# First attention of a fused transformer kernel: side work of a group's second half moved to other steps

## The chip, the cores and the metric

The kernel runs on one core of a Trainium2 chip. The metric is the time of one execution on the device, in microseconds (us); the median of several executions counts.

## The reference

The kernel computes six residual stages on `x` of 4 x 1024 tokens with 128 features: a mixture of experts, an attention (16 heads of 8 features, causal), the same mixture again, a feed-forward layer with quantised weights and activations, a second attention and the feed-forward layer again. The change touches the first attention alone:

```python
qkv = x @ Wqkv.T
q, k, v = map(merge_heads, jnp.split(qkv, 3, axis=-1))      # 4 x 16 heads x 1024 x 8
dots = jnp.einsum('bhid,bhjd->bhij', q, k) * dh ** -0.5
dots = jnp.where(causal_mask, -jnp.inf, dots)
attn = jax.nn.softmax(dots, axis=-1)
out = jnp.einsum('bhij,bhjd->bhid', attn, v)
return out.transpose(0, 2, 1, 3).reshape(b, t, d) @ Wout.T + bout
```

## The kernel before

Each engine runs a program of its own, written out by hand, and semaphores order them. `attention0_stage` works in 16 groups: a group is one of 4 sequences and 4 of the 16 heads. Its loop `main(G)` stands in the programs of TensorE, ScalarE and VectorE, with the same 20 steps in each. While group G is worked off, scores of group G+1 are made for its row maxima, and queries and keys of group G+2 are projected.

In step e of `main(G)` TensorE issues, in this order:

- `max_unit(G + 1, e)` (L1698, and L1702 for the mask where the unit lies on the diagonal, in steps 0, 1, 3, 5, 8, 11, 15 and 19): scores of group G+1, which VectorE reduces to maxima (L1966);
- the side work that this step has, if any: `turn_maximum` (L1710, L1712), `project` (three matmuls, L1648) or `turn_output` (L1745; `turn_batch`, L1751, in steps 7 and 8 of every fourth group). All side work writes the one tile `pX`;
- `values` (L1738), in steps 5 to 8, 10, 12, 14, 16 and 18 of the same group, and in steps 0, 1 and 2 for the group before;
- `exp_unit(G, e)` (L1724): scores of group G, transposed, which ScalarE exponentiates (L1881).

The score tiles are three, `pS[0]` to `pS[2]`, and uses of them go round in the order maximum, exponential, maximum, exponential. `buffer_free` makes each use wait until the use three places before has been read: by VectorE's reduction if that was a maximum, by ScalarE's exponential if it was one.

ScalarE's program has, ahead of the exponential of a step, what belongs to the side work of the step: `keep_high` behind a projection (L1859) and `keep_maximum` (L1863); `keep_output` (L1868) stands in steps 3 and 9. VectorE's program has `split` (L1955) in the step behind a projection and `output` (L1985, L1990) in the step behind `turn_output`, ahead of that step's reduction. SP's queue copies keys (L1604) once a group's third split is done and the queries' halves (L1613) once `keep_maximum` is done.

The steps of the side work are constants, which all three programs read (L1574 to L1576): `AT_M1`, `AT_O1`, `AT_FIN`, `AT_O0`, `AT_M0` for the turns and `AT_PROJECT` for the four projections. Projections are made for groups 0 to 13 of the loop (`further`), the maximum of the next group for 0 to 14 (`more`).

Of the kernel before, what the change touches and what calls it, by code (L numbers as in the profile page):

```python
# [67 lines left out]
def need(engine, sem, n):  # L68

    if not isinstance(n, int) or n > 0:  # L70
        engine.wait_ge(sem, n)
# [1412 lines left out]
def attention0_stage(nc, C, name, Wt):  # L1484
# [9 lines left out]
    with Scope(nc, name) as s:  # L1494
# [76 lines left out]

        AT_M1, AT_O1, AT_FIN, AT_O0, AT_M0 = 2, 5, (7, 8), 11, 15  # L1574
        Q_LOW, K_LOW, K_HIGH, Q_HIGH = 2, 0, 1, 3
        AT_PROJECT = (3, 9, 13, 17)  # L1576
        ORDER = (Q_LOW, K_LOW, K_HIGH, Q_HIGH)
        VALUES_AT, NEXT_AT = (1, 3, 5, 8, 9, 11, 13, 15), (10, 12, 14, 17)

# [13 lines left out]
        with nc.Block() as block:  # L1593
# [45 lines left out]
            def _(pe):  # L1639
# [66 lines left out]
                def turn_maximum(G, half):  # L1706

                    need(pe, m_wide, 2 * (2 * G + half + 1))
                    c = slice(half * 512, half * 512 + 512)
                    mm(pX[:, :], identr[:, :], Q[G % 2][:, c], start=True, stop=False, skip_group_check=True)  # L1710
                    for j in range(4):
                        last = mm(pX[:, j * P:(j + 1) * P], mw[:, 4 * half + j, :, :].rearrange("p h c -> p (h c)"), identr[:, :],  # L1712
                                  start=False, stop=(j == 3), skip_group_check=True)
                    last.then_inc(m_turned, 1)
# [27 lines left out]
                def turn_output(G, half):  # L1742
                    need(pe, o_kept, 2 * G + half + 1)
                    for j in range(4):
                        last = nc.tensor.transpose(pX[:, j * P:(j + 1) * P], oT[:, j * P:(j + 1) * P], ident[:, :])  # L1745
                    last.then_inc(o_turned, 1)

                def turn_batch(sv, half):
                    need(pe, o_normed, 8 * (sv + 1))
                    for j in range(4):  # L1750
                        last = nc.tensor.transpose(pX[:, j * P:(j + 1) * P], at[:, half * 4 + j, :], ident[:, :])  # L1751
                    last.then_inc(fin_turned, 1)

                def main(G):
                    more, further, first = G + 1 < NG, G + 2 < NG, G % 4 == 0 and G > 0
                    for e in range(NE):
                        if more:
                            max_unit(G + 1, e)
                        if e == AT_M1:
                            need(pe, split_done, min(4 * (G + 2), 4 * NG))  # L1760
                            need(pe, m_kept, 2 * G + 1)
                            turn_maximum(G, 1)
                        if e == AT_PROJECT[0] and further:
                            need(pe, m_kept, 2 * G + 2)
# [4 lines left out]
                        if e in AT_FIN and first:  # L1769
                            need(pe, o_normed, 2 * G)  # L1770
                            need(pe, fin_kept, 2 * (G // 4 - 1) + AT_FIN.index(e))
                            turn_batch(G // 4 - 1, AT_FIN.index(e))
                        if e == AT_PROJECT[1] and further:
                            need(pe, split_done, 4 * (G + 2) + 1)
# [4 lines left out]
                        if e == AT_O0:  # L1779
# [4 lines left out]
                            turn_output(G, 0)  # L1784
                        if e == AT_PROJECT[2] and further:
                            need(pe, o_normed, 2 * G + 1)
                            project(G + 2, K_HIGH)
                        if e == AT_M0 and more:
# [4 lines left out]
                            turn_maximum(G + 1, 0)  # L1793
                        if e == AT_PROJECT[3] and further:
                            need(pe, m_kept, 2 * G + 3)
# [56 lines left out]
            def _(act):  # L1852
                a = nc.scalar

                def keep_high(G, i, k):

                    need(act, proj_done, 4 * G + k + 1)
                    need(act, split_done, 4 * G + k)
                    a.activation(high[:, :], bank(G, i), ACT.Identity, bias=rows[:, 1 - i // 2:2 - i // 2]).then_inc(high_done, 1)  # L1859

                def keep_maximum(G, half):
                    need(act, m_turned, 2 * G + half + 1)
                    a.activation(Q[G % 2][:, half * 512:half * 512 + 512], pX[:, :], ACT.Copy).then_inc(m_kept, 1)  # L1863
# [11 lines left out]
                def exponentials(G, e):  # L1875

                    j, half, kt, q, width = EU[e]
                    need(act, st_ready, NE * G + e + 1)
                    if e == FIRST_OF[j]:
                        need(act, pv_done, NJ * G + j - 3)  # L1880
                    a.activation(Pr[j % 4][:, :, q * P:(q + width) * P], heads(G, EXPONENTIAL, e)[:, :, 0:width * P],  # L1881
                                 ACT.Exp, scale=DH0 ** -0.5).then_inc(exp_done, 1)

                def main(G):
                    more, further, first = G + 1 < NG, G + 2 < NG, G % 4 == 0 and G > 0
                    for e in range(NE):
# [8 lines left out]
                        if e == AT_M0 and more:  # L1895
                            keep_maximum(G + 1, 0)
                        if e in AT_PROJECT and further:
                            keep_high(G + 2, ORDER[AT_PROJECT.index(e)], AT_PROJECT.index(e))
                        exponentials(G, e)
# [191 lines left out]
def build(nc, d, out):  # L2091

    with Scope(nc, "k") as s:
# [43 lines left out]

        with_parts("s1", lambda t: moe_stage(nc, C, "m1", MoeWeights(nc, C, t), 0))
        with_parts("s2", lambda t: attention0_stage(nc, C, "z", Attention0Weights(nc, C, t)))
        with Scope(nc, "s4") as t:  # L2140
            weights = Fp4Weights(nc, C, t)
# [60 lines left out]
```

## Time and profile before

| | |
|---|---|
| median of 3 runs | 1816.44 us (1812.13 to 1817.76) |
| the profiled execution | 1817.8 us, its span 1815.9 us |
| TensorE, matmuls | 1531.9 us busy, 84% of the span |
| VectorE | 1198.9 us, 66% |
| ScalarE | 973.0 us, 54% |
| GpSimd | 687.6 us, 38% |
| mean granted clock of TensorE | 0.922 |

In the rows below PE is TensorE's matmuls, ACT is ScalarE and DVE is VectorE. A row of a timeline has the start in the span, the duration, the engine, the line, the operation with the tile written and the tiles read, and how many instructions are merged in the row; in brackets stands the idle time of the engine ahead of it and what ended that. Matmuls are pipelined and their ends are modelled, so rows of TensorE overlap; distances between starts are what is issued. The loop of the first attention runs from 347 to 845 us. The groups of the loop are counted from 0; group 2 starts at 411.21 us, and group 14 is the last but one.

### The profile page before, as it was taken

Reading aid. Unit: us, or ns where it says so; the run is one execution under the profiler, and the core shown is the slowest. Engines: PE = TensorE matmul, PEld = TensorE weight load, DVE = VectorE, ACT = ScalarE, POOL = GpSimd, SP = SyncE. Lnnn points to the kernel's source line nnn. Section 1 sums busy time; section 2 is a strip of 40 time slices with the busy share of each in tenths; the row PEclk is TensorE's granted clock in tenths of the full one; section 3 lists DMA queues with packets and bytes.
Section 4 is the critical chain, followed back from the end, with each engine's and each line's share of the span. In section 5 each row is a group of like instructions: output and inputs, shape, how many; then the busy total and the mean of one; then the engine's idle time right before and its main releaser. Section 6 shows DMA issues by size and latency. Waiting matters only on the chain. (4 is left out here: it accounts for less than half of the span.)

```text
span 1815.9 us, 35251 instructions
## 1 busy us (share of the span) xinstructions
PE 1531.9 (84%) x12541; PEld 1013.9 (56%) x12543; DVE 1198.9 (66%) x2260; ACT 973.0 (54%) x1727; POOL 687.6 (38%) x1145
## 2 busy tenths in 40 slices
PE   6999966999999999998799996456888889888874
PEld 5568853544444444444666885244666666666653
DVE  6635558688888888882763565656566777766445
ACT  2424422377777777775342442324667667667651
POOL 0687643011111111111078764342344454453342
PEclk9999988599999999998699998677999999999987
DMA  7122420111111111110513342100000000000000
GB/s 256 35 78 79 138 89 27 23 40 31 25 42 30 42 30 40 32 24 14 207 40 90 86 132 82 48 0 1 2 2 2 5 8 5 5 8 8 7 4 12
DMA packets 50492, 83.09 MB, mean 46 GB/s; under 512 B 11124, under 2 KB 35124, under 8 KB 49652
## 3 DMA queue, kind: packets, MB, share of 16 engines
q1 hardware_dynamic: 41236, 62.07, 11.9%
q0 software_dynamic: 9088, 18.76, 3.1%
q8 instruction: 107, 1.75, 0.4%
q14 instruction: 61, 0.50, 0.1%
HBM read 43.18 MB, written 31.22 MB: 41 GB/s over the span
## 5 line engine op out<-in xcount | busy, mean ns | idle before, releaser
L1966 DVE TENSOR_REDUCE z_parts<-z_pS 128x8 f32<-128x1024 f32 (+1 forms) x320 | 350.4, 1116 | 56.2 <-PE z_pS L1698 34.9
L1881 ACT ACTIVATE z_Pr<-z_pS 128x1024 f32<-128x1024 f32 (+1 forms) x320 | 297.1, 938 | 122.3 <-PE z_pS L1724 120.9
L2070 POOL TENSOR_SCALAR_AFFINE_SELECT z_Pr<-z_Pr 128x512 f32<-128x512 f32 x128 | 80.5, 634 | 452.0 <-ACT z_Pr L1881 452.0
L356 POOL DMA_INDIRECT slot_results<-m_yq,m_xq x156 | 152.9, 980 | 74.6 <-ACT m_yq L561 43.1
L332 POOL DMA_INDIRECT slot_rows<-m_XN,m_dest x128 | 129.3, 1010 | 95.4 <-DVE m_dest L650 60.1
L1738 PE MATMUL z_pO<-z_Pr,z_V 128*9 128x512 f32 (+3 forms) x1536 | 160.7, 490 | 3.1 <-ACT z_oT L1868 1.6
L1724 PE MATMUL z_pS<-z_QM,z_QK 64*128 64x512 f32 (+1 forms) x640 | 150.9, 470 | 1.3 <-DVE z_parts L1966 0.2
L1724 PEld LDWEIGHTS z_pS<-z_QM,z_QK 64*128 64x128 f32 x640 | 59.8, 185 | 155.9 <-issue 108.9
L1698 PE MATMUL z_pS<-z_KM,z_Q 64*128 64x512 f32 (+1 forms) x640 | 131.4, 407 | 15.3 <-ACT z_Pr L1881 15.0
L974 PE MATMUL f_gup<-s_wguT,f_xT 128*128 128x352 f32 x234 | 101.1, 516 | 33.6 <-DVE f_src L1281 18.9
L1156 ACT ACTIVATE f_vb<-f_p 64x256 f32<-64x256 f32 x256 | 96.8, 378 | 32.9 <-PE f_p L949 30.1
L705 DVE TENSOR_TENSOR m_h<-m_sg,m_gu 128x512 f32<-128x512 f32 x78 | 53.7, 688 | 91.1 <-ACT m_sg L553 91.0
L1281 DVE TENSOR_TENSOR f_src<-f_sg,f_gup 128x176 f32<-128x176 f32 x117 | 38.5, 329 | 106.9 <-ACT f_sg L1125 106.3
L553 ACT ACTIVATE m_sg<-m_gu 128x512 f32<-128x512 f32 x78 | 46.6, 597 | 101.6 <-PE m_gu L450 101.6
L1125 ACT ACTIVATE f_sg<-f_gup 128x176 f32<-128x176 f32 x117 | 37.6, 321 | 109.6 <-PE f_gup L974 109.3
L597 DVE TENSOR_TENSOR m_h<-m_sg,m_gu 128x512 f32<-128x512 f32 x64 | 44.0, 687 | 60.7 <-PE m_gu L374 54.2
L1698 PEld LDWEIGHTS z_pS<-z_KM,z_Q 64*128 64x128 f32 x640 | 62.2, 190 | 37.9 <-ACT z_Pr L1881 25.6
L1444 POOL TENSOR_TENSOR f_pm<-f_Pn,k_mask 128x512 f32<-128x512 f32 x64 | 82.7, 1307 | 1.3 <-DVE f_Pn L1316 1.3
L1412 POOL TENSOR_SCALAR f_neg<-f_sc 128x60 f32<-128x60 f32 (+2 forms) x36 | 12.7, 352 | 185.9 <-DVE f_sc L1260 169.3
L1420 POOL TENSOR_TENSOR f_q<-f_y,f_neg 128x256 f32<-128x256 f32 x32 | 19.9, 621 | 163.2 <-issue 161.4
L529 ACT ACTIVATE m_sg<-m_gu 128x512 f32<-128x512 f32 x64 | 38.1, 598 | 79.1 <-PE m_gu L370 77.9
L450 PE MATMUL m_gu<-s_wh,m_xqh 128*128 x156 | 70.9, 455 | 9.1 <-issue 7.9
(298 smaller groups left out, 3871.7 us busy)
## 6 DMA issues: line engine op xcount, KB each, us to landing
slot_rows<-in_c_pad SPq DMA_DIRECT2D x2, 5070.0 KB, 24.5
m_xq<-slot_rows SPq DMA_DIRECT2D x38, 260.0 KB, 3.1
z_QM<-z_Q SPq DMA_DIRECT2D x128, 64.0 KB, 2.0
z_KM<-z_QK SPq DMA_DIRECT2D x60, 128.0 KB, 2.4
m_raw<-in_gu SPq DMA_DIRECT2D x2, 2048.0 KB, 8.6
m_XN<-slot_results SPq DMA_DIRECT2D x8, 512.0 KB, 4.3
m_raw<-slot_results SPq DMA_DIRECT2D x8, 512.0 KB, 5.6
slot_results<-m_yq,m_xq POOLq DMA_INDIRECT x156
```

The lines of the kernel that those rows point to most:

```text
L332: g_.indirect_dma_start(xs_dram, bass.IndirectOffsetOnAxis(dest[:, k, t:t + 1], 0), XN[:, t, 2 - XO[k]:2 - XO[k] + ROW], None).then_inc(se ...
L356: g_.indirect_dma_start(y_dram, bass.IndirectOffsetOnAxis(xq[q % RING][:, j % QT, TAG[list_of(j)]:TAG[list_of(j)] + 1].bitcast(I32), 0), y ...
L450: last = mm(gu[r % 2][:, u, :], xv[q % 2][:, c], wt[:, bass.ds(es[u] * GU, GU)], start=a, stop=b)
L974: mm(bank[:, 0:INNER], xT[:, j * P:(j + 1) * P], wguT[:, c, :, :].rearrange("p a k -> p (a k)"), start=True, stop=True).then_inc(gated, 1)
L1156: last = a_.activation(vb[j % 2][a * 64:(a + 1) * 64, g * 256:(g + 1) * 256].rearrange("p (k d) -> p k d", k=4), heads, ACT.Copy)
L1444: g_.tensor_tensor(pm[j % 2][:, :, :, :], Pn[:, h0:h0 + 8, :].unsqueeze(3).to_broadcast([P, 8, SEQ1, PER]), mask16[:, :].unsqueeze(1).unsq ...
L1698: last = mm(b[:, 2 * pair:2 * pair + 2, 0:width * P], Q[G % 2][r, qt * P:(qt + 1) * P], KM[G % 2][r, :, kb * P:(kb + width) * P], start=Tr ...
L1724: last = mm(b[:, 2 * pair:2 * pair + 2, 0:width * P], QK[G % RING][r, kt * P:(kt + 1) * P], QM[half][r, :, q * P:(q + width) * P], start=T ...
L1738: last = mm(pO[32 * h:32 * h + DH0 + 1, lo:512], V[:, (G // 4) * KT + kt, 4 * (G % 4) + h, :], Pr[j % 4][:, h, lo:512], start=(kt == 0), s ...
L1881: a.activation(Pr[j % 4][:, :, q * P:(q + width) * P], heads(G, EXPONENTIAL, e)[:, :, 0:width * P], ACT.Exp, scale=DH0 ** -0.5).then_inc(e ...
L1966: v.tensor_reduce(parts[:, qt, kb:kb + width, :].rearrange("p t h -> p h t"), b.rearrange("p h (t k) -> p h t k", k=P), AX.X, ALU.max).the ...
L2070: g_.affine_select(blk, blk, [[0, 4], [1, P]], ALU.is_ge, 0.0, base=0, channel_multiplier=-1).then_inc(selected, 1)
```

## The change

Five constants change. The turn of the output's first half goes from step 11 to step 12, the turn of the next group's maximum from 15 to 16, and the last three projections from 9, 13 and 17 to 10, 14 and 18. The first projection (step 3), the other turns (steps 2 and 5), `keep_output` and the steps of the values stay. ScalarE's and VectorE's parts of the side work move with the constants, VectorE's being one step behind. So steps 10, 12, 14, 16 and 18 hold values and side work, and steps 9, 11, 13, 15, 17 and 19 hold scores alone.

```diff
-        AT_M1, AT_O1, AT_FIN, AT_O0, AT_M0 = 2, 5, (7, 8), 11, 15
+        AT_M1, AT_O1, AT_FIN, AT_O0, AT_M0 = 2, 5, (7, 8), 12, 16
         Q_LOW, K_LOW, K_HIGH, Q_HIGH = 2, 0, 1, 3
-        AT_PROJECT = (3, 9, 13, 17)
+        AT_PROJECT = (3, 10, 14, 18)
         ORDER = (Q_LOW, K_LOW, K_HIGH, Q_HIGH)
```

## Rows read from the trace of the kernel before

**Rows 1.** Busy time by stretch: stretch, length, five engines' busy, clock, DMA, GB/s

```profile
347.00:853.00 506.00, 483.14 (x3495) 205.41 (x3495) 399.81 (x514) 365.03 (x448) 80.48 (x128) 0.99 0.14 32
...
806.50:812.70 6.20, 5.52 (x40) 2.23 (x40) 4.80 (x7) 4.48 (x5) 0.00 (x0) 1.00 0.00 0
...
822.33:834.00 11.67, 9.35 (x87) 3.61 (x85) 2.34 (x6) 10.18 (x15) 3.76 (x6) 1.00 0.10 25
...
834.00:845.00 11.00, 10.50 (x68) 3.04 (x72) 0.55 (x2) 8.20 (x10) 1.27 (x2) 0.84 0.01 1
```

**Rows 2.** Waits from 380 to 790 us (us in total, times, longest)

```profile
PE z_pS L1698 <- ACT z_Pr L1881: 12.4, 25, 0.8
```

**Rows 3.** Timeline of TensorE in group 2: start us, duration us, engine, line, operation

```profile
411.21 0.39 PE L1698 MATMUL z_pS<-z_KM,z_Q 64*128 64x256 f32 x2 [0.20 <-ACT z_Pr L1881]
...
425.25 0.50 PE L1724 MATMUL z_pS<-z_QM,z_QK 64*128 64x512 f32 x2
...
425.92 0.50 PE L1648 MATMUL z_pX<-s_xh,s_wh 128*128 128x512 f32 x1
...
426.81 0.49 PE L1724 MATMUL z_pS<-z_QM,z_QK 64*128 64x512 f32 x2
...
427.14 0.40 PE L1698 MATMUL z_pS<-z_KM,z_Q 64*128 64x512 f32 x2
...
427.47 1.05 PE L1738 MATMUL z_pO<-z_Pr,z_V 128*9 128x512 f32 x8
...
428.45 0.50 PE L1724 MATMUL z_pS<-z_QM,z_QK 64*128 64x512 f32 x2
...
429.50 0.60 PE L1745 MATMUL z_pX<-k_ident,z_oT 128*128 128x128 f32 x4
...
430.03 0.50 PE L1724 MATMUL z_pS<-z_QM,z_QK 64*128 64x512 f32 x2
...
435.56 0.48 PE L1710 MATMUL z_pX<-z_Q,k_identr 128*128 128x512 f32 x1
...
436.36 0.50 PE L1724 MATMUL z_pS<-z_QM,z_QK 64*128 64x512 f32 x2
...
441.07 0.50 PE L1724 MATMUL z_pS<-z_QM,z_QK 64*128 64x512 f32 x2
...
442.78 0.38 PE L1698 MATMUL z_pS<-z_KM,z_Q 64*128 64x256 f32 x2 [0.19 <-ACT z_Pr L1881]
```

**Rows 4.** Timeline of TensorE, group 14, the last but one

```profile
806.13 0.50 PE L1724 MATMUL z_pS<-z_QM,z_QK 64*128 64x512 f32 x2
...
807.75 0.50 PE L1698 MATMUL z_pS<-z_KM,z_Q 64*128 64x512 f32 x2 [0.60 <-ACT z_Pr L1881]
...
814.00 0.50 PE L1698 MATMUL z_pS<-z_KM,z_Q 64*128 64x512 f32 x2 [0.20 <-ACT z_Pr L1881]
...
814.43 1.04 PE L1738 MATMUL z_pO<-z_Pr,z_V 128*9 128x512 f32 x8
...
818.55 0.39 PE L1724 MATMUL z_pS<-z_QM,z_QK 64*128 64x256 f32 x2
...
819.62 0.50 PE L1698 MATMUL z_pS<-z_KM,z_Q 64*128 64x512 f32 x2 [0.16 <-ACT z_Pr L1881]
```

**Rows 5.** Timelines of ScalarE and VectorE, groups 2 and 14

```profile
426.03 1.23 DVE L1966 TENSOR_REDUCE z_parts<-z_pS 128x8 f32<-128x1024 f32 x1 [0.31 <-PE z_pS L1698]
...
427.19 0.69 ACT L1859 ACTIVATE z_high<-z_pX,k_rows 128x512 fp32r<-128x512 f32 x1
...
427.91 0.75 DVE L1955 SCALAR_TENSOR_TENSOR z_QK<-z_high,k_rows,z_pX 128x512 fp32r<-128x512 f32 x1 [0.66 <-ACT z_high L1859]
...
806.67 1.02 ACT L1881 ACTIVATE z_Pr<-z_pS 128x1024 f32<-128x1024 f32 x1 [0.36 <-PE z_pS L1724]
```

**Rows 6.** Timeline of TensorE, steps 3 to 5 of group 2

```profile
417.43 0.52 PE L1724 MATMUL z_pS<-z_QM,z_QK 64*128 64x512 f32 x2
...
419.19 0.50 PE L1698 MATMUL z_pS<-z_KM,z_Q 64*128 64x512 f32 x2 [0.77 <-ACT z_Pr L1881]
```

## The prediction

> **What bounds the kernel now.** I read first the busy time by stretch of the first attention's main loop, 347 to 853 us. TensorE is busy for 483 of its 506 us, VectorE for 400 and ScalarE for 365, and the granted clock is 0.99, the upper level of 2.4 GHz [rows 1]. So TensorE's order of issue sets the time here, and little else can. The ends of matmuls are modelled, so I don't take TensorE's work from busy time but from the distance between starts in the timeline. Then I read the waits: over thirteen groups (380 to 790 us) score matmuls of the maximum waited for ScalarE 25 times, 12.4 us in all, under 1 us a group [rows 2]. Last I read the timeline of one group.
>
> I write M(e) for the two score matmuls of the maximum in step e (L1698), E(e) for those of the exponential (L1724), M(0') for the first of the next group. The three score tiles are handed round in the order M, E, M, E, so M(e+2) writes the tile that the exponential of step e must have read, and E(e+1) the tile that the reduction of M(e) must have read. Step pitches in one ordinary group [rows 3], start to start: M to what follows 0.33 us (427.14 to 427.47); a projection 0.89 (425.92 to 426.81); values of 512 columns 0.98 (427.47 to 428.45); turning the output 0.53 (429.50 to 430.03); turning the maximum 0.80 (435.56 to 436.36). Before the change odd steps hold side work and even steps values, so a step is about 1.5 to 1.7 us either way. From M(10) to M(0') the group takes 442.78 - 427.14 = 15.64 us.
>
> **What a step with scores alone costs.** The trace has such steps: in the last group but one there is nothing left to project, and its steps 9, 13 and 17 hold scores alone. There M(10) starts at 807.75 after E(8) at 806.13: **1.62 us**, and TensorE idles until the exponential ends [rows 4]. The parts are seen on ScalarE: the exponential starts 0.54 us behind E(8), at 806.67, runs 1.02 us, and M(10) starts 0.06 us behind its end [rows 4, 5]. TensorE's own work between E(8) and M(10) is only M(9) and E(9): the row of M(10) has 0.60 us of idle time ahead of it, so that work took 1.02 us at most. Where the exponential is half as wide, E(16) to M(18) is 1.07 us (818.55 to 819.62) [rows 4]. Behind such a wait an M takes 0.43 us and not 0.33, as 814.00 to 814.43 shows [rows 4]. For M(0') the distance from E(18) is 1.71 us already today (441.07 to 442.78) [rows 3].
>
> **The change part by part.** It removes and adds no instruction. It moves one turning of the output (11 to 12), one of the maximum (15 to 16) and three projections (9, 13, 17 to 10, 14, 18) into the steps that also hold values. ScalarE's keeping of the high part (L1859, 0.69 us) and VectorE's splitting (L1955, 0.75 us) move with them. So steps 9, 11, 13, 15, 17 and 19 get scores alone, and each step e+2 behind a full step e starts when its exponential is read. For an ordinary group:
> - M(10) waits for the exponential of step 8: 425.25 + 1.62 = 426.87, that is 0.27 us earlier than now, since the projection in step 9 is gone.
> - Steps 10 and 11: 0.43 + 0.89 + 0.98 + 1.62 = 3.92.
> - Steps 12 and 13: 0.43 + 0.53 + 0.98 + 1.62 = 3.56.
> - Steps 14 and 15: 3.92, as 10 and 11.
> - Steps 16 and 17: 0.43 + 0.80 + 0.98 + 1.07 = 3.28.
> - Steps 18 and 19: 0.43 + 0.89 + 0.98 + 1.71 = 4.01.
>
> Together 18.69 us against 15.64, less the 0.27: **2.78 us more a group**. The mask matmuls of steps 11, 15 and 19 lie in the wait and cost nothing more; without that cover they would cost 0.33 each.
>
> Fourteen groups (0 to 13) project and have all five moves: 14 x 2.78 = 38.9 us. Group 14 has only the two turnings, two of the five moves: 2/5 of 2.78 is 1.1 us (an estimate; 0 and 2.78 are its ends). Group 15 has no maxima; its turning moves between two exponentials that ScalarE works off anyway, so I take 0 with 0.53 us as the upper end [rows 3]. The sum is 40.0 us. The profiled execution took 1817.8 us, of which 1815.9 are its span, and 40 us more make 1857.8; the median of the runs shown is 1.4 us below it, so the forecast is 1816.4 + 40.0 = **1856 us**.
>
> Things that I cost at nothing, and their cover. *ScalarE's moved work*: in step 10 the projection ends 1.3 us behind M(10) and keeping the high part takes 0.69 us [rows 5], while values run 0.98 us on TensorE; ScalarE is free again before the exponential of step 10 can start (0.54 us behind E(10)). Without that cover the exponential would be late: the nearest row is step 3, where the projection stands directly ahead of E(3), and E(3) to M(5) is 1.76 us (417.43 to 419.19) [rows 6]. That gives the upper bound of the latency. *VectorE's moved split*: the wait for the high part stands ahead of the reduction of step 11, which is queued behind it; but the split begins when ScalarE is done, some 2 us behind M(10), ends 0.75 us later, and M(11) starts only at 0.43 + 0.89 + 0.98 + 0.33 = 2.6 us and runs 0.40 us itself [rows 3]. Two reductions and a split are 2 x 1.23 + 0.75 = 3.2 us [rows 5] in a pair of 3.9, so VectorE isn't late. *SP's copies*: queries of the next group are spread after the maximum is turned in step 16; from there to M(0') it is 442.78 - 435.56 = 7.2 us now and 3.28 + 4.01 - 0.43 = 6.9 after, so that queue keeps its lead; the keys' copies start a step later and end well ahead of the next group by the same measure.
>
> Bounds. If an M behind a wait takes 0.33 us all the same, and a projection ahead of values is as short as turning the maximum (0.80), a group loses 2.78 - 5 x 0.10 - 3 x 0.09 = 2.0 us: 14 x 2.0 + 0.8 = 29 us, 1845. If the latency behind the projections is 1.76, a group loses 2.78 + 2 x 0.14 + 0.05 = 3.1 us, with 1.2 for group 14 and 0.53 for group 15 some 45 us: 1861. I take the middle values, since group 14 shows the same sequence.
>
> **The rivals.**
> *The change comes to nothing.* TensorE has the same instructions, and if it used the light steps to run ahead nothing would be lost: 1816 us. For it speaks that all sums of work are equal. Against it speak rows that show the wait in light steps today [rows 4, 6]; with three tiles M(e+2) can't pass the exponential of step e.
> *Faster.* In the old order VectorE has 3.2 us of work in a pair of steps of 3.2 us, and its splits stand close ahead of reductions that TensorE then awaits. Put into a long step, the split has room, and the waits that are left vanish: at most the 12.4 us of thirteen groups [rows 2], 13 us for fourteen: 1803 us. It decides only if M(e+2) can follow at once, that is if the distance from E(e) falls from 1.62 below TensorE's own 1.02 us. Even the half-wide exponential, at 1.07, is over that.
> *The clock falls.* Idle time now repeats in each second step. In the loop's last group, where TensorE was busy for 9.35 of 11.67 us (822 to 834 us), the granted clock was 0.84 in the 11 us behind it, so part of them ran at the lower level of 1.2 GHz [rows 1]. If the second half of each group (18.7 us) ran at 0.84, it would take 19% more, 3.6 us a group on top of the forecast: 1856 + 50 = 1906 us. Against it: in group 14, from 806.5 to 812.7 us, with light steps and the same kind of idle time (busy 5.52 of 6.20 us), the clock stayed at 1.00 [rows 1].
> The Trainium skill, in TensorE: Matmul & The Clock Gate, section "A second HAM failure mode: psum-queue depth-cycling", tells of a kernel in which short idles between groups of matmuls, as PSUM banks were cycled, made the clock swing between its two levels. By that rule this rival would hold; the stretch of group 14 does not bear it out here.
>
> **How the numbers follow.** The forecast has 0.85, nothing 0.08, faster 0.04, the clock 0.03. The predicted time is the forecast's, 1856 us. The range takes in the bounds 1845 and 1861 and some 3 us on each side for what the run and group 15 may add: 1842 to 1865; the rivals outside are left out with 0.15. A measurement of this kernel can tell about 0.3% (5.4 us) from no change. So faster 0.04, same 0.08, slower 0.88.
>
> **What would show it.** Right: groups of about 34.4 us (now 31.57: M(0) at 411.21, M(0') at 442.78 [rows 3]); M(12), M(14), M(16), M(18) and M(0') each behind an idle of TensorE that ScalarE's exponential ends, E(10) to M(12) at 1.62; score matmuls waiting for ScalarE some 90 times in thirteen groups in place of 25; a granted clock still of 0.99; all else in the kernel unchanged. Wrong: no idle time in light steps, or E(e) to M(e+2) far from 1.62, or E(e+1) waiting for VectorE's reduction, which would put the cost on the split, or a granted clock well under 1 in the loop.

## The result and the profile after

The changed kernel takes 1856.9 us (median of 10 runs, 1846.7 to 1859.3) where the kernel before takes 1813.7 us (10 runs): a ratio of **1.0231, 95% interval 1.0208 to 1.0254**, slower. The profiled execution is one of the short ones, 1847.6 us with a span of 1845.7, so places are compared by distances within the loop and not by whole times. Starts are rounded in the rows; group times and their differences are of unrounded starts, and can differ from the rows by 0.01 or 0.02 us.

First the page of the changed kernel: its span, and the row of TensorE's, VectorE's and ScalarE's busy time.

```profile
span 1845.7 us, 35251 instructions
PE 1532.1 (83%) x12541; PEld 1008.2 (55%) x12543; DVE 1206.1 (65%) x2260; ACT 974.4 (53%) x1727; POOL 687.7 (37%) x1145
```

The counts of instructions are those of before, and TensorE's busy time is the same too (1532.1 against 1531.9): no work was added, and yet the time grew. Next the busy time by stretch, which answers to [rows 1]: the whole loop, one ordinary group, the second half of that group, and two pieces of the last group.

```profile
338.80:878.80 540.00, 492.75 (x3467) 205.61 (x3467) 406.18 (x512) 362.46 (x444) 79.19 (x126) 0.99 0.13 30
411.13:445.57 34.44, 31.46 (x224) 13.20 (x224) 27.09 (x35) 22.92 (x29) 5.03 (x9) 1.00 0.13 31
424.20:445.50 21.30, 19.16 (x124) 7.78 (x122) 16.24 (x18) 14.63 (x18) 1.28 (x3) 1.00 0.16 38
857.60:869.00 11.40, 9.31 (x87) 3.60 (x85) 2.33 (x6) 9.93 (x14) 3.76 (x6) 1.00 0.10 25
869.00:880.00 11.00, 9.52 (x72) 2.65 (x72) 0.55 (x2) 9.73 (x12) 1.77 (x3) 1.00 0.03 7
```

A group takes 34.43 us where it took 31.58 ([rows 3], M(0) to M(0')). In the second half TensorE now idles for some 2 of 21.3 us by its rows, and the clock is 1.00 all the same. The waits over the same thirteen groups, which answer to [rows 2]:

```profile
PEld z_pS L1724 <- DVE z_parts L1966: 69.1, 88, 0.9
PE z_pS L1698 <- ACT z_Pr L1881: 37.5, 79, 0.8
```

Matmuls of the maximum waited for ScalarE 25 times before, and wait 79 times now. The first of the two rows, TensorE's weight loads for E waiting for VectorE's reduction, was 30.2 us in 57 waits before; whether it costs anything is tested below with shorter reductions. The second half of one group on TensorE's timeline, which answers to [rows 3, 4]:

```profile
425.19 0.50 PE L1724 MATMUL z_pS<-z_QM,z_QK 64*128 64x512 f32 x2
...
426.81 0.49 PE L1698 MATMUL z_pS<-z_KM,z_Q 64*128 64x512 f32 x2 [0.60 <-ACT z_Pr L1881]
427.23 0.50 PE L1648 MATMUL z_pX<-s_xh,s_wh 128*128 128x512 f32 x1
...
428.13 1.05 PE L1738 MATMUL z_pO<-z_Pr,z_V 128*9 128x512 f32 x8
429.10 0.50 PE L1724 MATMUL z_pS<-z_QM,z_QK 64*128 64x512 f32 x2
...
430.72 0.49 PE L1698 MATMUL z_pS<-z_KM,z_Q 64*128 64x512 f32 x2
...
432.71 0.50 PE L1724 MATMUL z_pS<-z_QM,z_QK 64*128 64x512 f32 x2
...
434.33 0.50 PE L1698 MATMUL z_pS<-z_KM,z_Q 64*128 64x512 f32 x2 [0.65 <-ACT z_Pr L1881]
...
438.25 0.49 PE L1698 MATMUL z_pS<-z_KM,z_Q 64*128 64x512 f32 x2 [0.25 <-ACT z_Pr L1881]
...
441.56 0.50 PE L1698 MATMUL z_pS<-z_KM,z_Q 64*128 64x512 f32 x2 [0.23 <-ACT z_Pr L1881]
...
445.57 0.38 PE L1698 MATMUL z_pS<-z_KM,z_Q 64*128 64x256 f32 x2 [0.34 <-ACT z_Pr L1881]
```

Read it in pairs. E(8) at 425.19 to M(10) at 426.81 is 1.62 us; so is E(10) to M(12), 429.10 to 430.72, and E(12) to M(14), 432.71 to 434.33. In between TensorE does its light step and stops. Steps 10 and 11 together take 430.72 - 426.81 = 3.91 us, 12 and 13 take 3.61, 14 and 15 take 3.92, 16 and 17 take 3.31, 18 and 19 take 4.01.

### The profile page after: what moved, and what is told of

It is laid out like the page before. It is cut to its first block and busy times, and to the rows that moved or that the text cites. A ratio compares the mean times of both kernels' runs of the same rounds, so it can differ in the third digit from the quotient of the medians.

```text
span 1845.7 us, 35251 instructions
## 1 busy us (share of the span) xinstructions
PE 1532.1 (83%) x12541; PEld 1008.2 (55%) x12543; DVE 1206.1 (65%) x2260; ACT 974.4 (53%) x1727; POOL 687.7 (37%) x1145
## 3 DMA queue, kind: packets, MB, share of 16 engines
q1 hardware_dynamic: 41236, 62.07, 11.7%
HBM read 43.18 MB, written 31.22 MB: 40 GB/s over the span
## 5 line engine op out<-in xcount | busy, mean ns | idle before, releaser
L1881 ACT ACTIVATE z_Pr<-z_pS 128x1024 f32<-128x1024 f32 (+1 forms) x320 | 290.9, 939 | 149.2 <-PE z_pS L1724 148.0
L1698 PE MATMUL z_pS<-z_KM,z_Q 64*128 64x512 f32 (+1 forms) x640 | 136.0, 421 | 45.0 <-ACT z_Pr L1881 41.6
L1724 PE MATMUL z_pS<-z_QM,z_QK 64*128 64x512 f32 (+1 forms) x640 | 146.4, 457 | 0.6 <-DVE z_parts L1966 0.4
```

Of the source, the lines that this page charges most:

```text
L1698: last = mm(b[:, 2 * pair:2 * pair + 2, 0:width * P], Q[G % 2][r, qt * P:(qt + 1) * P], KM[G % 2][r, :, kb * P:(kb + width) * P], start=Tr ...
L1724: last = mm(b[:, 2 * pair:2 * pair + 2, 0:width * P], QK[G % RING][r, kt * P:(kt + 1) * P], QM[half][r, :, q * P:(q + width) * P], start=T ...
```

## The experiments

The theory: the whole loss is the wait of M(e+2) for the exponential of step e, which the side work of the odd step used to cover. Rival A: side work and values in one step are dear in themselves. Rival B: VectorE's reductions and splits set the pace of the pairs. "A group" below is the distance from M(0) of group 2 to M(0') in the run's trace.

### Side work ahead of the scores in the full steps

```diff
         AT_TAKE = (9, 3)
+        LATE = (10, 12, 14, 16, 18)
...
-                        if more:
+                        if more and e not in LATE:
                             max_unit(G + 1, e)
...
+                        if more and e in LATE:
+                            max_unit(G + 1, e)
                         for j in range(NJ):
```

> The changed kernel, with one thing altered in TensorE's order: in steps 10, 12, 14, 16 and 18 the score matmuls of the maximum are issued behind the step's side work and not ahead of it. Side work and values still share their steps, and odd steps still hold scores alone. Theory (the loss is the wait of M(e+2) for the exponential of step e, uncovered in light steps): the side work, 0.5 to 0.9 us, now fills that wait, so nearly all of the loss goes: a group takes 31.3 to 32.0 us (34.43 in the changed kernel, 31.58 before) and the whole kernel is within 0.5% of the kernel before. Rival A (side work and values in one step are dear in themselves, by the order of projection and values on TensorE or by ScalarE's and VectorE's parts coming late): the same pairs stay together, so a group stays at 34 us or more and the kernel 2% slower.

Measured: ratio 1.0064 to before, interval 1.0036 to 1.0092, and a group of 32.30 us. Waits of this run over its thirteen groups:

```profile
PE z_pS L1699 <- ACT z_Pr L1884: 16.3, 30, 0.8
PEld z_pX L1649 <- DVE z_at L1993: 3.9, 13, 0.3
PEld z_pX L1711 <- DVE z_QK L1958: 3.2, 13, 0.2
```

With the same pairs of work in the same steps, 2.13 of the 2.85 us a group are gone, and so are most of the new waits for ScalarE: 30 in place of 79. That is against A for this part. The result misses what the theory expected (a group of 31.3 to 32.0 us, the kernel within 0.5%): 0.72 us a group stay. The other two rows are weight loads of the side work that wait for VectorE to leave its one tile `pX`. Whether they cost time is seen from the distances between starts, here E(13), the projection of step 14, M(14) and its values:

```profile
426.87 0.40 PE L1725 MATMUL z_pS<-z_QM,z_QK 64*128 64x512 f32 x2
427.21 0.50 PE L1649 MATMUL z_pX<-s_xh,s_wh 128*128 128x512 f32 x1
...
428.10 0.50 PE L1699 MATMUL z_pS<-z_KM,z_Q 64*128 64x512 f32 x2
428.53 1.05 PE L1739 MATMUL z_pO<-z_Pr,z_V 128*9 128x512 f32 x8
```

The projection follows E(13) by 0.34 us, as without a wait, so its wait costs next to nothing. The turn of the maximum follows E(15) by 0.44 us, so its wait costs some 0.1 us. What stays lies mostly elsewhere: behind each of the five late M the values follow by 0.43 us, where they follow by 0.33 in the kernel before, together 0.5 us a group. No run shows what takes these 0.1 us.

### Shorter exponentials in both kernels

```diff
-                    a.activation(Pr[j % 4][:, :, q * P:(q + width) * P], heads(G, EXPONENTIAL, e)[:, :, 0:width * P],
+                    n = width * P // (2 if e in (10, 12, 14, 18) else 1)
+                    a.activation(Pr[j % 4][:, :, q * P:q * P + n], heads(G, EXPONENTIAL, e)[:, :, 0:n],
                                  ACT.Exp, scale=DH0 ** -0.5).then_inc(exp_done, 1)
...
```

> The changed kernel; the exponentials of steps 10, 12, 14 and 18 read and write only the first half of their columns (the other half of their probabilities is left out). Two small clears of the probability tiles are added ahead of the loop. Theory: the distance from E(e) to M(e+2) falls from 1.62 to about 1.1 us for steps 10, 12 and 14, and from 1.71 to about 1.2 for step 18; four times some 0.5 us, so a group takes about 32.3 us in place of 34.43. Rival A (the cost lies in the full steps themselves) and rival B (VectorE's reductions and splits set the pace of the pairs): 34.2 to 34.5 us, nothing gained.

> The same shortened exponentials in the kernel before. Theory: there each wait but the last of a group is covered by side work in the odd step, so shorter exponentials gain only the 0.1 to 0.3 us at M(0'): a group takes 31.2 to 31.5 us (31.58 before), and the difference to the changed kernel with the same edit falls from 2.85 to about 1 us or less. Rival A and B: the difference between the two kernels stays near 2.85.

Measured: a group takes 32.77 us in the changed kernel and 31.22 us in the kernel before. From the timeline of the first of them, E(12), M(13), E(13) and M(14):

```profile
441.45 0.50 PE L1724 MATMUL z_pS<-z_QM,z_QK 64*128 64x512 f32 x2
441.79 0.39 PE L1698 MATMUL z_pS<-z_KM,z_Q 64*128 64x512 f32 x2
442.02 0.39 PE L1724 MATMUL z_pS<-z_QM,z_QK 64*128 64x512 f32 x2
442.64 0.50 PE L1698 MATMUL z_pS<-z_KM,z_Q 64*128 64x512 f32 x2 [0.23 <-ACT z_Pr L1882]
```

The distance falls from 1.62 to 1.19 us, by 0.43, which is what the exponential got shorter (1.02 to 0.60 us). Shortening four exponentials gains 1.67 us a group in the changed kernel and 0.36 in the one before, where it tells only at M(0'). That is the theory's sign and against A and B, by which nothing would be gained or both kernels would gain alike. The size was missed on both sides: 2.1 us were expected and 1.67 came, and the difference between the kernels is 1.55 us and not about 1. The expectation had taken 0.5 us from the row of a half-wide unit, whose matmul is shorter too; and behind step 10 TensorE's own light step, with its mask matmuls, is 1.33 us long and ends last.

### Shorter reductions

```diff
-                    v.tensor_reduce(parts[:, qt, kb:kb + width, :].rearrange("p t h -> p h t"), b.rearrange("p h (t k) -> p h t k", k=P),
+                    b = b.rearrange("p h (t k) -> p h t k", k=P)
+                    v.tensor_reduce(parts[:, qt, kb:kb + width, :].rearrange("p t h -> p h t"), b[:, :, :, 0:P // 2] if n >= 9 else b,
                                     AX.X, ALU.max).then_inc(maxed, 1)
```

> The changed kernel; VectorE's reductions of steps 9 to 19 read only the first half of each key block (the maximum is taken over half of the scores there). Theory: VectorE is not what TensorE waits for, so a group stays at 34.3 to 34.45 us. Rival B (E(e+1) waits for the reduction of step e, or the splits delay the reductions): each pair gets some 0.3 to 0.6 us shorter, a group takes 32 to 33 us.

Measured: a group takes 34.43 us, to a hundredth what the changed kernel takes. A reduction on VectorE, and M(14) behind E(12) at 437.07:

```profile
437.84 0.69 DVE L1967 TENSOR_REDUCE z_parts<-z_pS 128x8 f32<-128x512 f32 x1 [1.04 <-PE z_pS L1698]
...
437.07 0.50 PE L1724 MATMUL z_pS<-z_QM,z_QK 64*128 64x512 f32 x2
...
438.69 0.49 PE L1698 MATMUL z_pS<-z_KM,z_Q 64*128 64x512 f32 x2 [0.65 <-ACT z_Pr L1881]
```

The reduction fell from 1.23 to 0.69 us and nothing moved: the distance is still 1.62 us. B falls. The weight loads for E that wait for VectorE fell from 69.1 us in 88 waits to 24.5 us in 36 over thirteen groups, and the group got no shorter: the waits that went had cost nothing.

### The two parts alone

Both edits are shown against the changed kernel; each takes one part of the change back.

```diff
-        AT_M1, AT_O1, AT_FIN, AT_O0, AT_M0 = 2, 5, (7, 8), 12, 16
+        AT_M1, AT_O1, AT_FIN, AT_O0, AT_M0 = 2, 5, (7, 8), 11, 15
```

> One part alone: the three projections go to steps 10, 14 and 18; the turns stay in 11 and 15. Theory, by the same step pitches: steps 9, 13, 17 and 19 turn light, 11 and 15 keep a turn and don't. M(10) 0.27 us earlier, steps 10 and 11 0.92 more, 12 and 13 0.26 less, 14 and 15 0.98 more, 16 and 17 0.69 less, 18 and 19 1.00 more: a group takes 31.58 + 1.7 = 33.3 us, and the loop some 24 us more than before. A rival by which each projection beside values costs the same (A): three fifths of 2.85, that is 33.3 too; by the rival that a pair's cost is the light step's wait alone, irrespective of what the next step holds, four light steps of 0.6: 34.0.

```diff
-        AT_PROJECT = (3, 10, 14, 18)
+        AT_PROJECT = (3, 9, 13, 17)
```

> The other part alone: the turns go to steps 12 and 16; the projections stay in 9, 13 and 17. Theory: only steps 11 and 15 turn light (both with mask matmuls, 0.33 us, inside the wait). Steps 10 and 11 0.30 us less, 12 and 13 0.63 more, 14 and 15 0.21 less, 16 and 17 0.91 more: 31.58 + 1.0 = 32.6 us a group, and the two parts alone add up to the whole, 2.7 us against 2.85 measured. If the two parts alone add up to much less or more, the cost lies in their combination.

Measured: 33.18 us a group with the projections alone moved (1.60 more than before), 32.71 with the turns alone (1.13 more). M(0) and M(0') of each, projections first:

```profile
413.59 0.38 PE L1698 MATMUL z_pS<-z_KM,z_Q 64*128 64x256 f32 x2 [0.34 <-ACT z_Pr L1881]
446.77 0.38 PE L1698 MATMUL z_pS<-z_KM,z_Q 64*128 64x256 f32 x2 [0.34 <-ACT z_Pr L1881]
```

```profile
412.11 0.38 PE L1698 MATMUL z_pS<-z_KM,z_Q 64*128 64x256 f32 x2 [0.19 <-ACT z_Pr L1881]
444.82 0.39 PE L1698 MATMUL z_pS<-z_KM,z_Q 64*128 64x256 f32 x2 [0.19 <-ACT z_Pr L1881]
```

The parts add up to 2.73 of 2.85 us, so next to nothing hangs on their combination. The step pitches gave 1.7 and 1.0; the figure of 34.0 for a light step that costs the same whatever stands beside it is excluded.

### The same wait in the kernel before, covered

The kernel before has one such wait left, at M(5) behind the light step 4: 0.77 us of idle time [rows 6]. First the turn and the values of step 5 were issued ahead of M(5), and then in step 0 the values ahead of M(0) as well.

```diff
+        LATE = (5,)
...
-                        if more:
+                        if more and e not in LATE:
                             max_unit(G + 1, e)
...
                             if AT_V[j] - NE == e and G > 0:
                                 values(G - 1, j)
+                        if more and e in LATE:
+                            max_unit(G + 1, e)
                         exp_unit(G, e)
```

> The kernel before, with one order altered: in step 5, where M(5) waits 0.77 us for the exponential of step 3 behind a light step 4, the turn of the output and the values are issued ahead of M(5). Theory: work of 1.5 us that needs no score tile covers the wait, so a group takes 0.6 to 0.8 us less, 30.8 to 31.0 us, some 10 us in all: ratio to before 0.993 to 0.996. If waits of this kind are taken up by something else (VectorE's reduction of step 5 coming late for E(6)), the group stays above 31.3 us.

```diff
-        LATE = (5,)
+        LATE = (0, 5)
```

> As the one before, and in step 0 too the values are issued ahead of M(0), where it waits 0.2 us for the exponential of step 18. Theory: 0.2 to 0.3 us a group more, 30.6 to 30.8 us; if VectorE's last reductions and the maximum's small steps then hold up E(1), nothing more than the kernel with step 5 alone.

Measured: slower than before, ratio 1.0058 (1.0033 to 1.0083) with step 5 alone and a group of 32.57 us; 1.0038 (1.0018 to 1.0058) and 32.30 us with step 0 too. The values ahead of M(0) thus gain the 0.27 us that was expected of them; step 5 misses its expectation. The timeline of the first of the two shows why:

```profile
417.93 0.75 DVE L1958 SCALAR_TENSOR_TENSOR z_Q<-z_high,k_rows,z_pX 128x512 fp32r<-128x512 f32 x1 [0.73 <-ACT z_high L1862]
418.60 1.22 DVE L1969 TENSOR_REDUCE z_parts<-z_pS 128x8 f32<-128x1024 f32 x1
418.73 0.42 PEld L1746 LDWEIGHTS z_pX<-k_ident,z_oT 128*128 128x128 f32 x4 [1.10 <-DVE z_Q L1958]
418.74 0.66 PE L1746 MATMUL z_pX<-k_ident,z_oT 128*128 128x128 f32 x4 [0.67 <-DVE z_Q L1958]
...
420.30 0.50 PE L1699 MATMUL z_pS<-z_KM,z_Q 64*128 64x512 f32 x2
...
421.16 1.23 DVE L1969 TENSOR_REDUCE z_parts<-z_pS 128x8 f32<-128x1024 f32 x1 [1.34 <-PE z_pS L1703]
```

The turn can't fill the wait, because it waits itself, 0.67 us, for VectorE to leave `pX` behind the projection of step 3. So M(5) is late, VectorE idles for 1.34 us and is then behind in steps 6 to 8. The theory had named work that needs no score tile; it also has to need no other tile that is still being emptied. The values alone meet that:

```diff
+                        if e == AT_V[0]:
+                            values(G, 0)
                         if more:
                             max_unit(G + 1, e)
...
-                            if AT_V[j] == e:
+                            if AT_V[j] == e and j > 0:
                                 values(G, j)
```

> The kernel before; in step 5 the values alone (0.98 us, which need neither a score tile nor the tile of the side work) are issued ahead of M(5), and the turn stays behind it. Theory: they fill the 0.77 us in which M(5) waits, without delaying M(5), and E(5) comes 0.98 us earlier; but VectorE then has steps 5 to 8 full (four reductions of 1.23 us, the output's two small steps and the maximum's three ahead of the reduction of step 7), so that E(8), which needs the reduction of step 7, comes only some 0.2 to 0.3 us earlier: a group takes 31.2 to 31.4 us, ratio 0.997 to 0.999. If VectorE is no bound there: 30.6 to 30.8 us, ratio 0.992.

```diff
-        AT_MAX = 7
+        AT_MAX = 9
```

> As the one before, and VectorE's three small steps of the maximum (0.8 us) go from step 7 to step 9, where VectorE idles in the kernel before. Theory: with them out of the way the reduction of step 7 is done in time and the gain comes through: a group takes 30.6 to 31.0 us, ratio 0.991 to 0.995. If the gain is lost to steps 9 to 18, where VectorE has 3.2 us of work in a pair of 3.2 us, the group stays at 31.2 to 31.6 us.

Measured: 0.9971 (0.9947 to 0.9996) and 31.27 us a group; with the maximum's small steps moved as well, **0.9948 (0.9923 to 0.9973)**, 1804.7 us against 1814.9, and 30.75 us a group. M(0) and M(0') of the second:

```profile
409.98 0.39 PE L1698 MATMUL z_pS<-z_KM,z_Q 64*128 64x256 f32 x2 [0.20 <-ACT z_Pr L1883]
440.73 0.38 PE L1698 MATMUL z_pS<-z_KM,z_Q 64*128 64x256 f32 x2 [0.20 <-ACT z_Pr L1883]
```

So covering the wait that was left gives 0.83 us a group, once VectorE's own queue lets it through. The places agree: E(5) comes 0.83 us earlier than before in both versions; at E(8) 0.31 us of that is left with the values alone, and 0.84 with the small steps moved. No run moves the small steps alone, but in the kernel before little could be had there: E(7) and E(8) follow their values by 0.54 and 0.34 us, as E(1) and E(2) do (0.55 and 0.34). The last version is faster than both kernels; it is 0.5% faster than the kernel before.

## Why the prediction was right, and where it was not

**The place and the mechanism.** Forecast: M(10), M(12), M(14), M(16), M(18) and M(0') behind an exponential, 1.62 us behind E where the unit is full. Measured 1.62 at each of steps 8, 10, 12 and 14, 1.08 at 16 and 1.71 at 18. The reordering and the shortened exponentials show that this wait makes the loss: covered, it gave back 2.13 of the 2.85 us. Of the 0.72 that stayed, 0.5 is seen as longer pitches of the new order; that the rest is not of rival A's kind was not shown.

**The sum of a group.** Forecast 3.92, 3.56, 3.92, 3.28 and 4.01 us for the five pairs, measured 3.91, 3.61, 3.92, 3.31 and 4.01; M(10) comes 0.25 us earlier and not 0.27. Together 2.85 us in place of 2.78. That holds because group 14 of the kernel before already ran the light steps which the change makes the rule, and the pitches of the full steps, taken from other steps, held too; the two bounds of 2.0 and 3.1 were wider than needed.

**The ends of the loop.** Group 14 loses 1.2 us by the distance of its first E to that of group 15, forecast 1.1. Two terms came out otherwise in the profiled execution. For group 0 the forecast took an ordinary group's 2.78 us; by the distance of its first E to that of group 1 it is 39.26 us in place of 34.20, 5.1 more. The granted clock was 0.54 in its first 14 us, in the kernel before 0.73, so TensorE came to its upper level later in this execution. The run with shorter reductions has the same order on TensorE; the stretches are of the changed kernel and of that run:

```profile
338.86:353.00 14.14, 13.22 (x50) 5.96 (x54) 8.95 (x12) 7.67 (x9) 2.06 (x4) 0.54 0.08 20
345.36:360.00 14.64, 13.07 (x72) 6.13 (x72) 10.07 (x16) 8.70 (x11) 2.54 (x4) 0.74 0.08 19
```

There group 0 takes 37.06 us, 2.86 more than in the kernel before at nearly the same clock. So the change costs group 0 what it costs an ordinary group, and the other 2.2 us go with the later rise of the clock. For group 15 the forecast took 0 to 0.53 us; its exponentials end 1.7 us sooner, 19.85 us from the first E to the last in place of 21.59. In that group's second half the clock was 1.00 (869 to 880 us) where it had been 0.84 [rows 1]. Group 15 has no maxima, so the run with M(5) late has the order of the kernel before in it, and it took 20.08 us there at a clock of 1.00 (843 to 853 us): 1.5 of the 1.7 us go with the clock. What decides where the clock rises was not tested.

The two deviations nearly cancel: from the first E to the last the loop is 41.5 us longer, forecast 40.0. Outside the loop the profiled execution is 11.7 us shorter than that of the kernel before. Of this, 7.0 us lie in the 37 us ahead of the loop, at a clock of 0.81 in place of 0.62; the run with shorter reductions takes 43.6 us there at 0.62, so it is not the order's doing. The medians differ by 43.2 us, and 1856 lies so near 1856.9 by luck: the forecast was built on 1816.4, the median of 3 runs, which is 2.7 us above the 1813.7 of 10 runs.

**What was taken to cost nothing.** ScalarE's and VectorE's moved work is indeed hidden: the distance behind the projections is 1.62 and not the 1.76 of the upper bound, and shorter reductions gain nothing. But one of the signs that the prediction named against itself did appear: weight loads for E wait longer for VectorE. As a sign it was badly chosen: with shorter reductions 44.6 us of these waits went, and no time with them.

**The rivals.** That nothing would come of it, and that it would be faster, fell with the result. The clock's fall did not come: 1.00 in the ordinary group, 0.99 over the loop. The Trainium skill's rule from TensorE: Matmul & The Clock Gate, section "A second HAM failure mode: psum-queue depth-cycling", that short idles between groups of matmuls can make the clock swing, is not what this trace shows, with idle times of 0.23 to 0.65 us in its rows in most pairs.

**The count of waits.** Some 90 were forecast in thirteen groups and 79 shown: M(12) starts at 430.72 with no idle time in its row, because the modelled ends of the mask matmuls reach into the wait. The distance between starts shows it all the same.

## What to carry to other kernels

On an in-order engine that feeds others through a few tiles, work that needs none of those tiles is what covers the time in which they are emptied; spread it so that each turn of the ring holds some, and don't gather it in every other step, even where all sums stay the same. Look in the trace for a place where the new pattern runs already (here the last group but one) and take the distances between starts from it. Before putting work into a wait, ask whether it waits for something itself.

## What the runs showed that was not expected

A unit that is issued late can cost another engine more than TensorE gains: with M(5) 9.42 us behind M(0) in place of 7.98, VectorE idled for 1.34 us and a group took 1 us more. And the same order on TensorE takes 39.26 or 37.06 us in its first group by where in it the granted clock rises (0.54 or 0.74 over its first 14 us): 2.2 us, not far from the 2.85 that the change costs a group.
